# Graph, attention and expert kernel: mixer groups in fewer gather steps, the first three groups routed inside the gather loop

## The diff under test

The mixer's keys take 33 steps instead of 41, so each later group stands eight steps earlier. The last steps of the loop now carry the routing of groups 0 to 2, five stages each, a group every two steps from step 192 on; the sends of groups 0 and 1 (eight scatters each) stand between gathers, in front of steps 199 and 201. The first pairs are listed in step 200. The second half of the experts' weights is loaded in pieces, three of the four before the last sums. Some buffers move to addresses that are free earlier, among them one for the transposed groups 0 to 2 (`zT_first`, in the place of `xa`). The work itself is the same.

```diff
-KV_LAST = (NB - 1) * 5 // 6
+KV_LAST = (NB - 1) * 2 // 3
 BEGIN = KV_LAST + 2
 EVERY = 12
 LOADED = BEGIN + FULL * EVERY + 12
+AHEAD_ROUTES = 3
+def routing(s):
+    return [(g, s - (LOADED + 2 + 2 * g)) for g in range(AHEAD_ROUTES) if 0 <= s - (LOADED + 2 + 2 * g) <= 4]
 def kv_step(b):
-    return b * 5 // 6
+    return b * 2 // 3
...
 # sync: loads and stores
+            store_v(0)
+            load_xb(2)
+            store_resid(FULL)
...
             sp.wait_ge(resid_stored, STORES)
+            load_expert(5)
+            load_expert(2)
+            store_v(1)
+            load_xb(3)
+            load_y(3)
+            sp.wait_ge(is_low_done, STEPS_G)
+            sp.wait_ge(logit_done, AHEAD_ROUTES)
+            load_expert(1)
+            sp.wait_ge(hot_done, STEPS_G)
+            sp.wait_ge(summed, STEPS_G * UNITS)
+            load_expert(0)
             sp.wait_ge(carried, NG)
-            for e in LATER:
-                load_expert(e)
             sp.dma_start(b2_b[:, :, :].rearrange("p e n -> p (e n)"), ...
-            for g in range(1, LEAD):
+            for g in range(2, LEAD):
...
 # gpsimd
+            def route_constants():
+                pool.wait_ge(ff2_done, FULL + 1)
+                pool.affine_select(out=tri_l[:, :], in_=ones[:, :], compare_op=ALU.is_gt, fill=0.0, base=0,
+                                   pattern=[[1, P]], channel_multiplier=-1)
+                pool.iota(tok_all[:, :], [[P, NB]], base=0, channel_multiplier=1)
+                pool.iota(part_col[:, :], [[0, 1]], base=0, channel_multiplier=2, allow_small_or_imprecise_dtypes=True)
+                seq(pool.iota(first_row[:, :], [[CAP, E]], base=0, channel_multiplier=0, allow_small_or_imprecise_dtypes=True))
+                pool.sem_inc(const_l, 1)
             for s in range(STEPS_G):
+                if s == LOADED + 3:
+                    route_constants()
+                if s == LOADED + 9:
+                    send(0, 0, TOPK * GB)
+                if s == LOADED + 11:
+                    send(1, 0, TOPK * GB)
...
+            send(2, 0, TOPK * GB)
+            pool.wait_ge(carried, NG)
             seq(pool.memset(empty[:, :, :], 0.0))
...
-            for g in range(LEAD - 1):
-                send(g, 0, TOPK * GB)
...
 # tensor
             for s in range(STEPS_G):
                 sum_half(s)
+                for g, l in routing(s):
+                    if l == 2:
+                        if g == 0:
+                            pe.wait_ge(late_in, 16 * LATE_DMAS)
+                            pe.wait_ge(fin_read, FULL + 1)
+                        turned(g, GB)
+                    if l == 3:
+                        routes(g, GB)
+                    if l == 4:
+                        pe.wait_ge(const_l, 1)
+                        ranked(g, GB)
...
-            turned(0, GB)
-            routes(0, GB)
-            turned(1, GB)
-            ranked(0, GB)
-            routes(1, GB)
-            ranked(1, GB)
-            turned(2, GB)
-            routes(2, GB)
-            ranked(2, GB)
             turned(3, GB)
             routes(3, GB)
             ranked(3, GB)
...
 # scalar, in step s
+                for g, l in routing(s):
+                    if l == 1:
+                        deviation(g)
+                    if l == 2:
+                        turned(g)
+                    if l == 4:
+                        odds(g)
...
 # vector, at the end of step s
+            def route_ahead(g, l):
+                if l == 0:
+                    read(g)
+                    spread_of(g)
+                if l == 1:
+                    if g == 0:
+                        dve.wait_ge(late_in, 16 * LATE_DMAS)
+                    dve.memset(zx[g][:, :, TOK:ZW], 0.0)
+                    norm(g)
+                if l == 3:
+                    prefer(g)
+                    mark(g)
+                if l == 4:
+                    if g == 0:
+                        route_start()
+                    weigh_shares(g)
+                    settle(g)
+                    if g == AHEAD_ROUTES - 1:
+                        list_pairs(0, STEP)
```

More of the change, by code:

```diff
@@ L93 @@
 assert BEGIN + FULL * EVERY + 16 < STEPS_G
+AHEAD_ROUTES = 3
+def routing(s):
+    return [(g, s - (LOADED + 2 + 2 * g)) for g in range(AHEAD_ROUTES) if 0 <= s - (LOADED + 2 + 2 * g) <= 4]
+assert LOADED + 2 + 2 * (AHEAD_ROUTES - 1) + 4 < STEPS_G
 def kv_step(b):
-    return b * 5 // 6
+    return b * 2 // 3
 def kv_at(s):
@@ L123 @@
 ZB = 3
+BELOW = 427
 assert TOPK * GB * P == STEP * PT
@@ L357, in program @@
         first_row = alloc(late, "first_row", [P, E])
-        empty = alloc(late, "empty", [P, 2, ZW])
-        zx = [alloc(late, f"zx{r}", [P, GB, ZW]) for r in range(ZB)]
-        zT = alloc(late, "zT", [P, KC, GB * P])
         lstats = alloc(late, "lstats", [P, GB, 6])
@@ L391, in program @@
         b1_sel = [alloc(late, f"b1_sel{q}", [P, HC]) for q in range(2)]
+        zx = [alloc(late, f"zx{r}", [P, GB, ZW]) for r in range(ZB)]
+        at_gather = alloc(late, "at_gather", [P, 32])
+        empty = alloc(late, "empty", [P, 2, ZW])
+        zT = alloc(late, "zT", [P, KC, GB * P])
+        zT_first = xa[:, :, :].rearrange("p t d -> p (t d)").rearrange("p (c n) -> p c n", c=KC)
         y_w = [alloc(late, f"y_w{q}", [P, 2, D]) for q in range(2)]
@@ L397, in program @@
         b2_b = alloc(late, "b2_b", [P, E, D])
-        below = alloc(late, "below", [P, 459])
+        below = alloc(late, "below", [P, BELOW])
         w_all = alloc(late, "w_all", [P, E, 2, HC * D])
@@ L536, in program @@
         EARLY = (3, 4, 6, 7)
-        LATER = (5, 0, 1, 2)
         def flagged(q, k, kept):
@@ L554, in sends_before, with z_turned_of @@
             return sum(16 * TOPK * blocks(n) for n in range(k, g + 1, ZB))
+        def z_turned_of(g):
+            return zT_first if g < AHEAD_ROUTES else zT
         def needed(k):
@@ L675, in _ @@
                     first_tail_loads()
-            store_resid(FULL)
             def store_v(g):
@@ L696, in load_y @@
                     load_rows(y[g % 3], resid, g, y_in[g % 3])
-            store_v(0)
-            load_xb(2)
             sp.wait_ge(resid_stored, STORES)
+            load_expert(5)
[9 more added lines that the diff above has]
+            load_expert(0)
             sp.wait_ge(carried, NG)
-            for e in LATER:
-                load_expert(e)
             sp.dma_start(b2_b[:, :, :].rearrange("p e n -> p (e n)"), eb2.rearrange("e n -> (e n)").partition_broadcast(P)).then_inc(bias_in, 16)
-            for g in range(1, LEAD):
+            for g in range(2, LEAD):
                 store_v(g)
@@ L809, in _, with send @@
             pool.iota(iota_g, [[1, NG]], base=0, channel_multiplier=0, allow_small_or_imprecise_dtypes=True).then_inc(iota_done, 1)
-            for s in range(STEPS_G):
+            def send(g, first, last):
+                pool.wait_ge(place_done, g + 1)
+                for n in range(first, min(last, TOPK * blocks(g))):
+                    j, m = n // TOPK, n % TOPK
+                    pool.indirect_dma_start(
+                        out=routed, out_offset=bass.IndirectOffsetOnAxis(ap=pos_r[g % ZB][:, m, j:j + 1], axis=0),
+                        in_=zx[g % ZB][:, j, :], in_offset=None).then_inc(z_sent[g % ZB], 16)
+            def route_constants():
[6 more added lines that the diff above has]
+                pool.sem_inc(const_l, 1)
+            for s in range(STEPS_G):
+                if s == LOADED + 3:
[4 more added lines that the diff above has]
+                    send(1, 0, TOPK * GB)
                 a, h = s // WIN % 2, s % ROWS
@@ L821, in _ @@
                         in_offset=bass.IndirectOffsetOnAxis(ap=t_dst[a][:, col:col + 1], axis=0)).then_inc(gathered[h][j // 2], 16)
-            pool.wait_ge(ff2_done, FULL + 1)
+            send(2, 0, TOPK * GB)
+            pool.wait_ge(carried, NG)
             seq(pool.memset(empty[:, :, :], 0.0))
-            pool.affine_select(out=tri_l[:, :], in_=ones[:, :], compare_op=ALU.is_gt, fill=0.0, base=0,
-                               pattern=[[1, P]], channel_multiplier=-1)
             for t in range(2):
[L829 to L833, removed]
-            pool.dma_start(routed[E * CAP:E * CAP + PT, :].rearrange("(t p) c -> p t c", p=P), empty[:, :, :]).then_inc(empty_in, 16)
[L836 to L842, removed]
+                last = pool.iota(empty[:, t, TOK:TOK + 1].bitcast(I32), [[0, 1]], base=NB * P + t, channel_multiplier=2)
+            seq(last)
+            pool.dma_start(routed[E * CAP:E * CAP + PT, :].rearrange("(t p) c -> p t c", p=P), empty[:, :, :]).then_inc(empty_in, 16)
             def send_tails(first, last):
@@ L1102, in contracted, with turned, routes, ranked @@
                     last.then_inc(ff2_done, 1)
+            def turned(g, nb):
+                pe.wait_ge(z_done, g + 1)
+                for c in range(KC):
+                    for j in range(nb):
```

(154 more changed lines are left out.)

## What the kernel has to compute

```python
xn = layernorm(x)                                  # x: 6250 x 256, float32
# graph part: 200,000 edges, gathered rows weighted and summed by destination
agg = segment_sum(edge_val[:, None] * (xn @ weight)[edge_col], edge_row)
gnn = relu(agg + bias + xn)
# mixer part: linear attention over all 6250 rows, then two layer norms and an FF of 1024
kv = einsum('blhd,blhe->bhde', phi(k), v);  z = 1 / (einsum('blhd,bhd->blh', phi(q), phi(k).sum(1)) + 1e-6)
h = layernorm(xn + einsum('blhd,bhde,blh->blhe', phi(q), kv, z) @ Wo + bo)
mix = layernorm(h + relu(h @ W1 + b1) @ W2 + b2)
x = x + gnn + mix
# experts: top 2 of 8, hidden 512
zn = layernorm(x) * gamma + beta
w, idx = softmax(top2(zn @ Wr + br))
out = x + sum over the 2 chosen e of w[e] * (gelu(zn @ W1[e] + b1[e]) @ W2[e] + b2[e])
```

## Where the time went without the edit

| | us |
|---|---|
| median of 3 runs | 3173.67 (3173.53 to 3178.89) |
| the profiled execution, its own time | 3177.89 |
| its span in the profile | 3176.1 |
| PE busy | 2450.4 (77%) |
| POOL busy | 2186.6 (69%) |
| DVE busy | 2039.7 (64%) |
| ACT busy | 1315.8 (41%) |
| gathers `rows<-support` on POOL, 1624 | 1581.5 |
| first and last gather start | 580.6, 2655.8 |
| expert products `ps<-zt_t,w_sel`, first and last start | 2727.4, 3159.7 |

### Its profile

How to read it: one execution, slowest core, us unless ns; L and a number is a source line. 1 busy time by engine, 2 the same in 40 slices (tenths; PEclk the granted TensorE clock), 3 DMA queues, 4 the chain that set the end, 5 groups by cost and what they waited for, 6 DMA issues and landing times.

```text
span 3176.1 us, 38348 instructions
## 1 busy us (share of the span) xinstructions
PE 2450.4 (77%) x10265; PEld 1812.1 (57%) x10265; DVE 2039.7 (64%) x4693; ACT 1315.8 (41%) x2998; POOL 2186.6 (69%) x2105
## 2 busy tenths in 40 slices
PE   6787866577777787786786886886886865799998
PEld 2665655444544455554554554654654543688887
DVE  7889989455555656757657657658667546665522
ACT  3343331354444343444344444443444431455543
POOL 0566657777777777777777777777777774565653
PEclk9666665698888798898898998898988876799999
DMA  3111140544445345444443454453453347556552
GB/s 116 38 40 40 33 109 16 100 123 117 124 113 126 103 118 130 118 117 126 118 119 115 122 128 117 118 131 117 117 126 116 106 119 270 147 134 134 125 106 44
DMA packets 420776, 352.02 MB, mean 111 GB/s; under 512 B 252838, under 2 KB 362092, under 8 KB 420460
## 3 DMA queue, kind: packets, MB, share of 16 engines
q0 software_dynamic: 105664, 244.72, 29.2%
q1 hardware_dynamic: 306428, 97.05, 13.9%
q10 hardware_dynamic: 8496, 8.09, 0.7%
HBM read 284.10 MB, written 59.99 MB: 108 GB/s over the span
## 4 chain that ended last, share of the span: by engine, by line
POOL 25%; PE 23%; issue 11%; DVE 11%; DMA 9%; DVEq 1%; ACT 1%; POOLq 0%; SPq 0%; ACTq 0%
POOL rows L819 23%; PE ps L1025 6%; DMA rows<-support,t_dst 5%; PE ps L1099 5%; DVE R L1705 4%; DMA out<-y_w,zt 3%; PE ps L1215 3%; PE ps L1203 3%; PE ps L1091 2%; POOL out L861 2%; PE ps L1059 1%; PE ps L1071 1%; POOL routed L840 1%; DVE xnT L1765 1%; PE ps L1072 1%
## 5 line engine op out<-in xcount | busy, mean ns | idle before, releaser
L819 POOL DMA_INDIRECT rows<-support,t_dst x1624 | 1581.5, 974 | 494.9 <-issue 467.2
L1025 PE MATMUL ps<-rows,hot 128*128 128x256 f32 x3248 | 922.3, 433 | 399.4 <-DMA rows<-support,t_dst 261.9
L1705 DVE TENSOR_TENSOR R<-R,ps 128x256 f32 x1624 | 682.4, 420 | 695.7 <-PE ps L1025 488.7
L1025 PEld LDWEIGHTS ps<-rows,hot 128*128 128x128 f32 x3248 | 661.2, 214 | 641.6 <-DMA rows<-support,t_dst 359.7
L1365 ACT ACTIVATE hot<-is_low,t_w 128x128 f32<-128x128 bf16 x1624 | 690.8, 514 | 180.6 <-DVE is_low L1690 98.8
L793 POOL DMA_INDIRECT slots<-rec,st_pos x224 | 316.7, 1414 | 249.8 <-ACT rec L1278 98.8
L861 POOL DMA_INDIRECT out<-y_w,zt x105 | 166.4, 1585 | 165.5 <-DMA out<-y_w,zt 92.4
L966 PE MATMUL ps<-spread,piece 128*128 128x64 bf16 x1568 | 198.2, 302 | 105.3 <-DVE spread L1601 105.3
L966 PEld LDWEIGHTS ps<-spread,piece 128*128 128x128 bf16 x1568 | 190.1, 146 | 118.5 <-issue 72.6
L1215 PE MATMUL ps<-w_all,h_t 128*128 x840 | 194.6, 385 | 1.8 <-DVE y_w L2045 1.8
L1203 PE MATMUL ps<-zt_t,w_sel 128*128 128x256 f32 (+1 forms) x912 | 194.4, 367 | 1.8 <-issue 1.0
(11 more groups left out here) (298 smaller groups left out, 2969.3 us busy)
## 6 DMA issues: line engine op xcount, KB each, us to landing
rows<-support,t_dst POOLq DMA_INDIRECT x1624, 2.8
zt<-routed SPq DMA_DIRECT2D x48, 268.0 KB, 3.1
xa<-in_x SPq DMA_DIRECT2D x24, 512.0 KB
w_all<-in_L_ffn_W SPq DMA_DIRECT2D x16, 512.0 KB, 10.0
R<-zeros SPq DMA_DIRECT2D x1, 6400.0 KB, 28.8
xin<-in_x SPq DMA_DIRECT2D x12, 512.0 KB
support<-sup_sb ACTq DMA_DIRECT2D x12, 512.0 KB, 3.0
xf<-in_x SPq DMA_DIRECT2D x12, 512.0 KB
```

What stands on the lines that cost most here:

```text
L819: pool.indirect_dma_start(out=rows[h][:, j, :], out_offset=None, in_=support, in_offset=bass.IndirectOffsetOnAxis(ap=t_dst[a][:, col:col + ...
L1025: last = pe.matmul(ps[q][:, t * D:(t + 1) * D], lhsT=hot[o][:, q * 2 + t, :], rhs=rows[h][:, q * 2 + t, :], start=True, stop=True)
L1705: dve.tensor_tensor(out=there, in0=there, in1=ps[q][:, t * D:(t + 1) * D], op=ALU.add).then_inc(carried, 1)
```

## Measured

The edit hardly moved the run time (-0.49%).

The changed kernel takes 3160.87 us (median of 9 runs, 3152.14 to 3165.68) beside 3173.6 us for the kernel before (10 runs, 3172.11 to 3178.89): ratio 0.9951, 95% interval 0.9939 to 0.9963. It is faster by 0.5%: 12.7 us by the medians, 15.5 by the means, which the ratio compares. 20 were forecast. The profiled execution took 3163.5 us, its span is 3161.8 us.

What follows compares the result with a forecast made beforehand. GpSimd's gather queue was taken to pace the kernel until 2655 us, followed by an unoverlapped 71.7 us gap, mostly VectorE. Sum: 3173.7 - 21 (earlier first product) + 2 (stalls) = 3154 us, range 3142.0 to 3168.0.

Steps and rivals of the forecast that it cites:

- What bounds the loop: Gather loop: GpSimd's queue paces it, a gather every 1.24 us; VectorE has room, TensorE rises from 148 to 163 of 200.
- The price of the scatters and the constants: GpSimd queue in the gather loop: 16 more scatters at 1.25 us each cost 20 us, the constants about 2 us.
- The loop's length: Gather loop: scatters and constants move the last gather's start from 2655.76 to near 2678 us.
- The gap behind the loop: Last gather to first expert product: 7.5 us sums, 8.7 group 3's normalization, 11.9 to the product, which starts near 2706.
- the loads were to end near 2697: Behind the loop: group 2's eight scatters (10 us) and the loads after them run beside group 3's work, ending near 2697.
- The turns only move: From the first expert product on: the turns begin there and were expected only to move, the product coming 21 us earlier.
- the 2 us for stalls: Allowance of only 2 us for stalls, as gathers run up to four steps ahead of the sums.

## Looking back

### Why the prediction was right in direction and too large in size

The main cause of the measured gain of 12.7 us (by the medians): three groups' normalizing, logits and ranks left the stretch behind the last gather, where VectorE did them one after the other. That stretch fell from 71.7 to 28.7 us, 43.0 us. The price stands on the queue that paces the loop: the 16 scatters of two groups and the constants lengthen it by 21.2 and 1.2 us. With the scatters put behind the loop the kernel took 3149.6 us instead of 3160.9, and with only two of the three groups routed ahead 3173.8 us, as much as before the change.

- **What bounds the loop.** The prediction took GpSimd's issue of gathers as the pace, about 1.25 us each, with room on the other engines. Right. The compressed key stage raised TensorE's busy time from 148 to 165 us in 200 (163 were estimated) and GpSimd issued the same 158 gathers; alone, the compression left the time as it was (ratio 1.0003, 0.9992 to 1.0013).
- **The price of the scatters and the constants.** Predicted 20 and 2 us, measured 21.2 and 1.2 (the two gathers around GpSimd's small fills start 2.40 us apart instead of 1.25). Right. The page "DMA: Bandwidth & Descriptors" of the Trainium skill, section "Anatomy of one DMA — SWDGE (gpsimd) path", calls the time to make the descriptors small and lays most of about 2 us on completion. The total is near that (2.7 us from issue to landing in the median of the scatters), but for scatters of 128 rows the issuing side is not small: each holds the queue for 1.3 us, and here that is the whole price.
- **The loop's length.** Predicted +22 us, measured +27.0 between the first and the last gather. Of the 4.6 us that scatters and constants don't explain, 3.4 are there by step 185, before any routing. The traces of the six kernels spread over 10 us at that step (1890.9 to 1900.8 us from the first gather), and the one that reached it first has the compressed key stage too, so this part isn't resolved by one trace of each kernel. Steps 190 to 198 took 84.0 us against 81.5, 1.2 of it the constants: routing hardly slowed the gathers.
- **The gap behind the loop.** Predicted 28.1 us: 7.5 for the last sums, 8.7 for group 3's normalization, 11.9 up to the first product. Measured 28.7: 7.3, 9.1 and 12.3. Right in every term. One statement beside it was wrong: the loads were to end near 2697, with 9 us to spare. The first tile load landed near 2707.0, level with group 3's ranks. The prediction counted the scatters and one tile load, but not the order of the sync queue, where that load stands behind weights, biases, two stores and four row loads and was issued at 2700.53. How level the two are was shown by a run with four experts' weights loaded behind the last addition: the load was issued at 2706.06, TensorE waited 9.4 us for it, and the kernel took 3168.4 us. The earlier weights are therefore not a side matter; without them more than half of the gain is lost.
- **The turns only move.** The prediction expected the stretch behind the first product only to move. This is the step that failed. The first product came 18.4 us earlier, but from there to the end it took 452.8 us instead of 448.7, and 4.1 us of the gain were gone. The traces with three groups ahead show 452.8, 452.7 and 452.8 us, those with none or two 448.7, 447.2 and 448.6. Of this, 1.3 us lie behind the last accumulation on `out`, in the instruction with which GpSimd closes the program: from that accumulation's start to the end of the span it is 8.65 us in the four kernels that route inside the loop, the one with two groups too, and 7.34 in the two that don't. The rest lies in several places between. It is neither TensorE's work nor its clock: up to that accumulation TensorE was busy 422.3 of 439.8 us in the kernel with the key stage alone and 422.3 of 444.1 in the changed one, with a granted clock of 0.98 in both, so it idled longer. Why, no run isolates; that stays open.

In the profiled pair the sum is -2.4 (the loop began earlier, in the sort, which the change doesn't touch) + 27.0 - 43.0 + 4.1 = -14.3 us; the medians differ by 12.7. The forecast was -21 + 2. What is missing is the longer loop and the longer turns, 5.0 and 4.1 us; the 2 us for stalls and the earlier start of the loop cover a part of them.

### What to carry to other kernels

Work that leaves a serial tail for a loop is free only on engines that don't pace the loop. Split it by engine: here VectorE's, TensorE's and ScalarE's part of the routing went into the gather steps at no price that these traces resolve, while GpSimd's part cost its full length there and was cheaper behind the loop, beside another group's arithmetic (11.3 us less by the medians). And when a gap is cut to less than half, look up what else was waiting in it with time to spare: the in-order queue that issues the loads was 9 us from mattering in the forecast and at zero in the trace.

### What the runs showed of the hardware

- A plain indirect DMA of 128 rows takes nearly the same share of the GpSimd queue as gather or as scatter: 0.95 and 0.97 us in most lines, plus 0.30 us until the next. The scatters that accumulate on `out` take 1.56.
- A scatter's landing is far from constant: in the changed kernel 2.7 us in the median, 2.4 to 2.5 with little beside it, up to 7.5 when weights, biases and stores were moving at the same time, and 6.87 us in the chain of the kernel with all 24 behind the loop.
- Beside the sync queue's 512 KB transfers the first tile loads took 5.9 us in the median to land, against 3.2 us over the whole kernel; in the kernel whose tile loads were issued after that traffic had ended, 4.1 us.
- While the DMA engines were full, the sync queue itself was slow to issue: one store, one `work<-resid` and one `work<-xnb` load of the changed kernel held it for 2.58, 2.66 and 2.12 us, where the last `work<-resid` load of the kernel with the weights behind took 0.36.
- The changed kernel's runs spread over 13.5 us (3152.14 to 3165.68), more than the whole gain, and the time at which a given gather step is reached differs by 10 us between traces of nearly the same program. One trace of each does not resolve terms of a few microseconds in the loop; the stretch behind the first product, in contrast, came out within 0.2 us in the three traces with three groups ahead.
